# A recommendation tower: pair products in half bursts, two look-ups' second halves moved behind the first products, vectors stored in runs of two samples

### Which function is being tuned?

```python
ids = (512, 26)                                  # one id per sample and table
e = stack([tbl_f[ids[:, f]] for f in range(26)], axis=1)      # (512, 26, 128)
T = concatenate([r_dense[:, None, :], e], axis=1)             # (512, 27, 128)
Z = einsum('bnd,bmd->bnm', T, T)
z = Z[:, iu0, iu1]                               # 351 pairs above the diagonal
h = concatenate([z, r_dense], axis=1)            # (512, 479)
h = maximum(h @ W_top1 + b_top1, 0)              # (512, 512)
h = maximum(h @ W_top2 + b_top2, 0)              # (512, 256)
y = h @ W_top3                                   # (512, 1)
```

### What was edited?

- `vecs` keeps samples in runs of two: the two numbers of neighbouring samples lie side by side for each vector (`RUN = 2`), so that columns read for one sample are two elements apart.
- The last two look-ups handle the first 256 samples in the loop; their second halves (`rest`) come behind the first and second pair products.
- From the third half on, the products are issued in bursts of 32 matmuls, with quarters of a layer or a transpose between them, and the order of the stages on TensorE, DVE and ACT is another.
- At the start TensorE transposes the identity 8 and 10 times, with a result that nobody reads, the second id spread has a copy in a bank of its own, and the dense quarters of tile 0 stand behind the first four look-ups.
- Some groups of transposed vectors change engine between DVE and ACT (`SCALAR_GROUPS`), and `h2_sb` has two buffers.

```diff
-RUN = 1
+RUN = 2
...
-SCALAR_GROUPS = (0, 1, 3, 4, 6, 8, 10, 12, 14)
+SCALAR_GROUPS = (0, 1, 2, 3, 4, 6, 8, 13, 14)
+WARM = (8, 10)
...
-        h2_sb = sb("h2_sb", [P, N2, TILE])
+        h2_sb = sb("h2_sb", [P, 2, N2, TILE])
...
             def high_part(f, first, n):
                 for k in range(KH):
-                    if first == 0 and k in (0, KD // 2):
-                        pe.wait_ge(onehot_dve, 2 * f + (1 if k == 0 else 2))
-                    if first == 0 and k == KD:
-                        pe.wait_ge(onehot_act, f + 1)
+                    parts = f + (1 if f == NH - 1 and first else 0)
+                    if k in (0, KD // 2):
+                        pe.wait_ge(onehot_dve, 2 * parts + (1 if k == 0 else 2))
+                    if k == KD:
+                        pe.wait_ge(onehot_act, parts + 1)
...
+
+            def rest(f):
+                high_part(f, B // 2, B // 2)
+                low_part(f, B // 2, B // 2).then_inc(rest_ready, 1)
...
             def first_layer(t, i):
-                if i == 0:
-                    if t:
+                if t:
+                    if i < 2:
                         pe.wait_ge(h1_act, t)
-                    if t >= 2:
+                    else:
+                        pe.wait_ge(h1_dve, t)
+                        pe.wait_ge(h2_dve, t)
+                    if t >= 2 and i < 2:
                         pe.wait_ge(y_out, t - 1)
-                if i == 2 and t:
-                    pe.wait_ge(h2_dve, t)
-                if t:
                     dense_part(t, i)
-                if i == 0:
-                    lifted(2 * t + 2)
+                lifted(2 * t + 2)
                 last = pairs_part(t, i, range(SLOTS))
...
             def third_layer(t):
+                if 0 < t < LAST:
+                    pe.wait_ge(y_out, t)
...
+
+            def warm_up(n):
+                for _ in range(n):
+                    nc.tensor.transpose(turned[:, 0, 0:P], ident[:, :], ident[:, :])
+
+            pe.wait_ge(ident_ready, 1)
+            warm_up(WARM[0])
             pe.wait_ge(pick_ready, 1)
             spread_ids(0, early[:, 0, :])
             spread_ids(0, found[:, 1, :])
             spread_ids(1, early[:, 1, :])
-            pe.wait_ge(dense_in, 16)
-            pe.wait_ge(w1d_in, 16)
-            dense_part(0, 0)
-            dense_part(0, 1, start=False)
-            dense_part(0, 2)
-            dense_part(0, 3, start=False)
-            for f in range(NH - 1):
+            spread_ids(1, turned[:, 1, :])
+            warm_up(WARM[1])
+            for f in range(NH - 2):
                 look_up(f, B)
+                if f == 0:
+                    pe.wait_ge(dense_in, 16)
+                    pe.wait_ge(w1d_in, 16)
+                if f < N1:
+                    dense_part(0, f, start=f % 2 == 0)
                 if f >= 2:
                     turn(f - 2)
+            look_up(NH - 2, B // 2)
+            turn(NH - 4)
             look_up(NH - 1, B // 2)
-            turn(7)
             pe.wait_ge(dense_out, 1)
             pe.wait_ge(found_out, NH)
             dot_products(0)
-            high_part(NH - 1, B // 2, B // 2)
+            rest(NH - 2)
+            pe.wait_ge(onehot_dve, 2 * NH + 2)
             dot_products(1)
-            low_part(NH - 1, B // 2, B // 2).then_inc(rest_ready, 1)
-            dot_products(2)
+            rest(NH - 1)
+            pe.wait_ge(rest_out, 1)
+            dot_products(2, 0, PER // 2)
+            turn(7)
+            pe.wait_ge(w1_in, 16)
+            first_layer(0, 2)
+            dot_products(2, PER // 2, PER // 2)
             turn(8)
-            pe.wait_ge(w1_in, 16)
+            first_layer(0, 3)
+            turn(9)
+            pe.wait_ge(rest_out, 2)
+            dot_products(3, 0, PER // 2)
             first_layer(0, 0)
-            pe.wait_ge(rest_out, 1)
-            dot_products(3, 0, PER // 2)
             first_layer(0, 1)
             dot_products(3, PER // 2, PER // 2)
-            first_layer(0, 2)
-            turn(9)
-            first_layer(0, 3)
-            dot_products(4)
+            turn(10)
             pe.wait_ge(w2_in, 16)
             second_layer(0)
+            dot_products(4, 0, PER // 2)
+            turn(11)
             first_layer(1, 0)
-            turn(10)
+            dot_products(4, PER // 2, PER // 2)
             first_layer(1, 1)
+            turn(12)
+            dot_products(5, 0, PER // 2)
             first_layer(1, 2)
-            turn(11)
             first_layer(1, 3)
+            dot_products(5, PER // 2, PER // 2)
+            turn(13)
+            second_layer(1)
+            dot_products(6, 0, PER // 2)
             pe.wait_ge(small_in, 48)
             third_layer(0)
-            dot_products(5)
-            second_layer(1)
-            turn(12)
+            dot_products(6, PER // 2, PER // 2)
+            first_layer(2, 2)
+            turn(14)
             first_layer(2, 0)
+            dense_part(LAST, 0)
+            dot_products(7, 0, PER // 2)
             first_layer(2, 1)
-            turn(13)
-            first_layer(2, 2)
             first_layer(2, 3)
+            turn_last()
+            dot_products(7, PER // 2, PER // 2)
             third_layer(1)
-            dot_products(6)
             second_layer(2)
-            turn(14)
-            dense_part(LAST, 0)
-            dot_products(7)
+            late_dot_products(0, PER // 2)
+            lifted(2 * TILES)
+            pairs_part(LAST, 0, range(EARLY))
             third_layer(2)
             dense_part(LAST, 2)
-            turn_last()
-            lifted(2 * TILES)
-            pairs_part(LAST, 0, range(EARLY))
-            pairs_part(LAST, 2, range(EARLY))
-            late_dot_products()
+            late_dot_products(PER // 2, PER // 2)
             pe.wait_ge(y_out, LAST)
             dense_part(LAST, 1)
             dense_part(LAST, 3, start=False)
             pairs_part(LAST, 1, range(EARLY))
+            pairs_part(LAST, 2, range(EARLY))
             pairs_part(LAST, 3, range(EARLY))
             pe.wait_ge(late_dve, 1)
...
-            def one_hot(f):
-                if f:
-                    dve.wait_ge(distance_ready, f + 1)
-                else:
-                    dve.wait_ge(ids_spread, 1)
-                if f >= 2:
-                    dve.wait_ge(found_ready, f - 1)
+            def compare(f, first, n_samples):
                 n = KD // 2
                 for k in (0, n):
                     nc.vector.tensor_tensor(
-                        onehot[:, f % 2, k:k + n, :],
-                        early[:, f % 2, :].unsqueeze(1).to_broadcast([HP, n, B]),
...
                     ).then_inc(onehot_dve, 1)
+
+            def one_hot(f, n_samples):
+                if f >= 2:
+                    dve.wait_ge(distance_ready, f + 1)
+                    dve.wait_ge(found_ready, f - 1)
+                else:
+                    dve.wait_ge(ids_spread, 1 + 2 * f)
+                compare(f, 0, n_samples)
...
                                         hot_high[:, f % 2, :, :].bitcast(f32), ALU.subtract).then_inc(low_ready, 1)
 
+            def keep_rest(f, n):
+                dve.wait_ge(rest_ready, n)
+                copy(one_vector(HOT_AT[f], B // 2, B // 2),
+                     found[:, f % 2, B // 2:B].rearrange("p (n r) -> p n r", r=RUN)).then_inc(rest_out, 1)
...
@@ -532,36 +570,34 @@
             nc.vector.tensor_tensor(rows[:, :], ids_sb[:, 0, :], ids_sb[:, 1, :], ALU.add).then_inc(rows_ready, 1)
             dve.wait_ge(hot_rows_ready, 1)
             for f in range(NH):
-                one_hot(f)
-                if f in (6, 9):
-                    vectors(f - 4)
+                one_hot(f, B if f < NH - 1 else B // 2)
             dve.wait_ge(dense_in, 16)
             copy(one_vector(DENSE, 0, B), dense_sb[:, :].rearrange("p (n r) -> p n r", r=RUN)).then_inc(dense_out, 1)
+            compare(NH - 1, B // 2, B // 2)
+            vectors(5)
+            products(0)
+            keep_rest(NH - 2, 1)
+            products(1)
             vectors(7)
-            products(0)
-            products(1)
-            dve.wait_ge(rest_ready, 1)
-            copy(one_vector(HOT_AT[NH - 1], B // 2, B // 2),
-                 found[:, (NH - 1) % 2, B // 2:B].rearrange("p (n r) -> p n r", r=RUN)).then_inc(rest_out, 1)
+            keep_rest(NH - 1, 2)
             products(2)
-            products(3)
             vectors(9)
             dve.wait_ge(small_in, 48)
             hidden(0)
+            products(3)
+            vectors(10)
+            vectors(11)
+            second_hidden(0, range(N2))
             products(4)
-            second_hidden(0, range(N2))
-            vectors(11)
+            vectors(12)
             hidden(1)
             products(5)
             second_hidden(1, range(N2))
-            vectors(13)
+            products(6)
             hidden(2)
-            products(6)
+            late_vectors()
+            products(7)
```

(75 more changed lines are left out.)

### Where does the old version spend its time?

One profiled execution on the slowest core, in us unless ns is written; L12 is line 12 of the kernel. 1 busy time (PEld: TensorE's weight loads), 2 busy tenths in 40 slices (PEclk: granted clock), 3 DMA queues, 4 the chain that ended last, 5 costly groups with the idle time before them and its releaser, 6 DMA issues.

```text
span 117.9 us, 3915 instructions
## 1 busy us (share of the span) xinstructions
PE 98.2 (83%) x1675; PEld 84.7 (72%) x1675; DVE 79.8 (68%) x168; ACT 77.3 (66%) x189; POOL 67.2 (57%) x71
## 2 busy tenths in 40 slices
PE   0549999999999989978457996999998996754992
PEld 0248788888888767867346995899998996553990
DVE  4598799999999999992809939390464239350421
ACT  5597499999999999842808688175065229560522
POOL 2777767778778777777777777677671000000000
PEclk9999999999999999999999999999999999999999
DMA  3989572654759922112222212222121000000000
GB/s 61 329 308 387 191 222 57 218 152 118 217 129 434 363 60 67 26 43 65 51 50 72 50 50 67 49 53 65 45 63 35 0 6 0 6 0 6 0 6 1
DMA packets 4679, 12.14 MB, mean 103 GB/s; under 512 B 1707, under 2 KB 1835, under 8 KB 4534
## 3 DMA queue, kind: packets, MB, share of 16 engines
q1 hardware_dynamic: 2594, 7.68, 19.7%
q0 software_dynamic: 2048, 4.20, 13.0%
q10 hardware_dynamic: 20, 0.02, 0.1%
HBM read 11.89 MB, written 0.00 MB: 101 GB/s over the span
## 4 chain that ended last, share of the span: by engine, by line
PE 47%; DVE 30%; issue 12%; DMA 4%; ACT 4%; SPq 1%; DVEq 0%
DVE onehot L496 21%; PE layers L348 15%; DVE hot_low L502 7%; PE early L327 6%; PE found L327 5%; DMA w1d_sb<-w_dense 4%; PE layers L343 4%; PE found L273 4%; PE found L278 4%; PE turned L303 2%; ACT pairs L575 2%; PE layers L375 2%; DVE pairs L207 2%; PE found L478 2%; PE early L339 1%
## 5 line engine op out<-in xcount | busy, mean ns | idle before, releaser
L256 POOL DMA_INDIRECT gathered<-table,rows x64 | 66.4, 1038 | 20.8 <-issue 19.2
L496 DVE TENSOR_TENSOR onehot<-early,hot_rows 128x1536 fp32r<-128x1536 f32 x20 | 34.2, 1752 | 2.9 <-PE early L265 1.5
L273 PE MATMUL found<-onehot,hot_high 128*128 128x512 f32 (+1 forms) x88 | 23.2, 403 | 2.5 <-issue 1.7
L575 ACT ACTIVATE pairs<-early 32x80 f32<-32x80 f32 (+2 forms) x56 | 12.1, 217 | 13.9 <-PE early L327 9.3
L278 PE MATMUL found<-onehot,hot_low 128*128 128x512 f32 (+1 forms) x88 | 20.7, 377 | 0.3 <-DVE hot_low L502 0.3
L273 PEld LDWEIGHTS found<-onehot,hot_high 128*128 128x128 f32 x88 | 16.1, 201 | 6.2 <-issue 1.8
L348 PE MATMUL layers<-pairs,w1p_sb 128*128 128x128 f32 x150 | 19.5, 277 | 0.3 <-DVE pairs L214 0.3
L348 PEld LDWEIGHTS layers<-pairs,w1p_sb 128*128 128x128 f32 x150 | 18.0, 192 | 0.6 <-DVE pairs L214 0.5
L278 PEld LDWEIGHTS found<-onehot,hot_low 128*128 128x128 f32 x88 | 15.5, 188 | 3.8 <-DVE hot_low L502 0.5
L207 DVE COPY pairs<-early 32x80 f32<-32x80 f32 x32 | 7.5, 233 | 8.6 <-PE early L327 8.2
L582 ACT ACTIVATE distance<-early,hot_rows 128x512 f32<-128x512 f32 x18 | 11.8, 743 | 1.9 <-PE early L265 1.8
(11 more groups left out here) (60 smaller groups left out, 87.9 us busy)
## 6 DMA issues: line engine op xcount, KB each, us to landing
hot_sb<-hot_table SPq DMA_DIRECT2D x10, 512.0 KB, 3.8
w1p_sb<-w_pairs SPq DMA_DIRECT2D x1, 1280.0 KB
gathered<-table,rows POOLq DMA_INDIRECT x64, 3.1
w_sb<-w SPq DMA_DIRECT2D x1, 512.0 KB
dense_sb<-dense_t SPq DMA_DIRECT2D x1, 256.0 KB, 3.9
w1d_sb<-w_dense SPq DMA_DIRECT2D x1, 256.0 KB, 5.2
ids_sb<-ids_and_base SPq DMA_DIRECT2D x1, 64.0 KB, 1.9
hot_ids_sb<-hot_ids ACTq DMA_DIRECT2D x1, 20.0 KB
```

Source lines behind the costliest of these rows:

```text
L256: nc.gpsimd.indirect_dma_start(gathered[:, c, :], None, table, bass.IndirectOffsetOnAxis(rows[:, c:c + 1].bitcast(u32), 0),).then_inc(land ...
L273: nc.tensor.matmul(found[:, f % 2, first:first + n], hot_high[:, f % 2, k, :], onehot[:, f % 2, k, first:first + n], start=k == 0, stop=False)
L496: nc.vector.tensor_tensor(onehot[:, f % 2, k:k + n, :], early[:, f % 2, :].unsqueeze(1).to_broadcast([HP, n, B]), hot_rows[:, k:k + n].uns ...
L575: return nc.scalar.activation(dst, src, ACT.Copy)
```

### How fast was the old version?

| what | us |
|---|---|
| time, median of 3 runs | 121.99 |
| range of the 3 runs | 119.72 to 122.57 |
| time of the profiled execution | 120.02 |
| span of its profile | 117.9 |
| TensorE busy | 98.2 (83%) |
| VectorE (DVE) busy | 79.8 (68%) |
| ScalarE (ACT) busy | 77.3 (66%) |
| GpSimd (POOL) busy | 67.2 (57%) |

### Did it help?

New time over old: 0.9367, so faster.

The kernel takes 111.25 us (median of 10 runs, 111.18 to 112.01) against 120.66 us for the kernel before, measured beside it (median of 10). The ratio is 0.9367, 95% interval 0.9321 to 0.9413: 6.3% faster. The span of the profiled execution fell from 117.9 to 110.1 us; that execution of the changed kernel took 111.95 us, 0.7 above the median.

The account below looks back on a forecast made before the run. DVE was taken to bound the kernel before about 52 us, and the gathers to be the floor after the change. 93 us for the last transposes plus 13.9 plus 2.1 outside the span gave 109, taken as 109.5, range 105.5 to 115.

Parts of the forecast that it names:

- The look-up stage: Before about 52 us, bound by DVE: waits of 1.05 and 0.41 us, half a one-hot (1.7) and copies (1.1) go, about 4 us.
- TensorE would catch up with the gathers: Behind the look-ups, TensorE's last transposes, at 102.6 to 105.0 us before, would end at about 91.6, perhaps 93 us.
- the floor: GpSimd's gathers, one every 1.25 us, the last issued at 87.86 and landing at 91.0 us, limit the last transposes.
- the sum: 93 us for the last transposes plus 13.9 behind them gives 107; with 2.1 us outside the span, 109.
- What lies behind the last transposes: From the last transposes to the span's end: 12.9 us, less 1.6 of issue gap, plus 2.6 of lifting: 13.9.
- half bursts may remove the gap: In the late products, behind the last transposes: shorter bursts might remove an issue gap of 1.59 us.
- nearly every stage has its inputs ready: TensorE's new order behind the look-ups: few stages would wait for data, so TensorE catches up with the gathers.
- an unseen wait: Allowance for a wait the forecast could not see, place not given: 109 us was raised to 109.5.
- The way to the other side: Small matmuls reading columns two elements apart slow down, copies gain nothing, new waits arise: 123 us; slower by over 2%: 0.03.
- its 13 ns: Extra time assumed for each of 640 small matmuls reading columns two elements apart, in the case that gave 123 us.

### Why was the prediction right, and where its sizes were off?

**The main cause of the measured outcome** is that TensorE no longer runs out of instructions. The instruction stream comes in blocks of 256 (128 matmuls with their weight loads; read from the spacing of the gaps and from the instruction transfers ahead of them), and bursts of small matmuls used up a block faster than 3.55 us. The kernel before stood idle for 6.8 us in five such gaps, and the kernel after has none over 0.3 us. Six kernels line up with these gaps, and one does not:

| kernel | gaps of that kind | ratio to before |
|---|---|---|
| changed | 0 us | 0.937 |
| changed, with joined bursts | 1.9 | 0.942 |
| changed, with the look-up stage of before | 2.2 | 0.944 |
| changed, with both | 6.4 | 0.986 |
| before, with runs of two | 6.0 | 1.004 (medians) |
| before | 6.8 | 1 |
| before, with half bursts alone | 5.2 | 1.027 |

The last one lost its gain elsewhere: the bursts moved forward waited for data, and the granted clock then fell to its lower level (0.50) for a few microseconds twice, so that TensorE was busy for 101.9 us instead of 98.2. Half bursts help only in an order in which their inputs are there.

The changed kernel removes the gaps in two ways that partly stand in for each other: short bursts with longer matmuls between, and the held-back second half of a look-up, which puts 16 longer matmuls between the first two bursts. That the second way is the held-back half, and not another part of the new look-up stage, was argued and not tried by itself. Either the short bursts or the new look-up stage alone brings most of the gain; without both, 1.4% is left for the new order, the division of copies and the runs of two. That the interval of this rest, 0.973 to 0.998, nearly touches 1 leaves its size open. A mean effect cannot be given to one part: the short bursts are worth 4.8 us with the old look-up stage (5.3 in the span of the two profiled executions: 4.2 of gaps and 1.1 of waits for lifted products) and 1.45 us, not clear of noise, with the new one. The rise from 1.9 to 2.2 us of gaps is within what the intervals can't tell apart.

**The look-up stage** (predicted: about 4 us earlier, from two waits, half a one-hot and a group of copies). Measured: 4.3 us, 53.05 to 48.75. With that stage put back the kernel took 113.49 us, 2.2 more by the medians, with intervals that overlap (0.9315 to 0.9569 against 0.9321 to 0.9413). No wait for gathers was left in that run, so part of the earlier start had been spent on them; but the run also has a gap for instructions of 2.2 us and a lower clock (0.56 to 0.59) for some 3 us behind it, so what the 4.3 us are worth by themselves stays open.

**TensorE would catch up with the gathers, and these become the floor.** Right in kind: the changed kernel waits for gathered chunks at 69.4 to 71.8 and 75.2 to 77.7 us, and with half of the gathers left out it took 106.56 us, 4.7 less. At the last transposes it was 5.3 us ahead, and 3.7 of these arose in the two stretches. But the floor acts at 77 us and not at the last group, as the sum had it: the last transposes started at 93.86 without a wait for a DMA, since 16.5 us of TensorE's own work stand between. Predicted were 91.6 to 93 us for their end; measured 94.5. The last gather itself was issued at 88.88 us, 1.0 later than the 87.86 that the forecast took over from the kernel before.

**What lies behind the last transposes** (predicted 12.9 us, less a gap of 1.6, more 2.6 for lifting the last half: 13.9). This is the term that was mis-sized: it measured 110.1 - 94.5 = 15.6 us. The gap did go. But what the new order puts behind the transposes is TensorE's own work: the second half of the eighth products, a third layer, the second layer of tile 2 (2.05 us), another third layer and a dense quarter; by the two timelines 1.8 us more lie between the transposes and the first late product (3.1 instead of 1.3), and 2.5 us more, the gap left out, from there to the end, since a third layer, a dense quarter and two quarters of pair products now stand behind the first late product. 12.9 - 1.6 + 1.8 + 2.5 = 15.6. The lifting runs beside that work and holds TensorE back by about 0.1 us. Of the 10.5 us gained until the last transposes, 2.7 are given back here.

**The prediction treated the issue gaps as a side matter** ("half bursts may remove the gap", 1.6 us of the tail). Its step "nearly every stage has its inputs ready" explained the catching up by data; the runs show that 6.8 us of it were missing instructions. The sum came out near since it went by the floor of the gathers, whatever kept TensorE from reaching it before: 109.5 against 111.25 us. That is in part luck, as the main cause was not in it. The 1.5 us at the transposes and 1.7 us behind them are what it lacked in the span; 0.5 us added for an unseen wait covered part of that, and the median execution is 0.7 us shorter than the profiled one.

**The way to the other side** (columns two elements apart slow the small matmuls). It didn't come: a matmul of the products is recorded with 194 ns in the median instead of 192, while ACT's copy of 512 found columns fell from about 1165 to 644 ns. That copy was off the path: with runs of one put back the changed kernel took 111.71 us, and runs of two alone left the kernel before at 119.52 us against 119.08. The forecast multiplied its 13 ns by 640 matmuls; the trace has 1152 of them, so the same 13 ns would have come to 15 us and not 8.

**Not tried by itself:** the transposes of the identity at the start. The first high part took 2.24 us after and 3.45 before, but the next DVE one-hot no longer waits for it, and they were undone only together with the rest of the look-up stage.

### What carries over to other kernels?

Count instructions as well as microseconds: where an engine's instruction queue refills in blocks, look whether "issue" gaps are a fixed number of instructions apart, and put longer instructions between bursts so that no block lasts less than the refill, here 3.55 us for 256. Halve bursts only where the inputs of the half that moves forward are there. Check each "issue" gap for another engine's copy that ends just at its end, since that one is a wait for data and needs another order. Gains in front of a fixed stream of transfers do not add up: ask how much slack is left to it, and what moves behind its last item.

### What did the runs show of the hardware?

- Gaps in TensorE's stream stood 127 or 128 matmuls (256 instructions) apart, with a transfer of about 16 KB on the instruction queue ahead of each, and the starts behind neighbouring gaps at least 3.55 us apart (3.55 twice and 4.53 in the kernel before; 3.83 with its bursts halved, 3.73 with the look-up stage of before and joined bursts).
- Halving bursts alone made the kernel 2.7% slower: TensorE was busy for 3.2 of 6 us in 54 to 60 us, and the granted clock then fell to its lower level in 60 to 64 us (0.66, 0.50). In the profiled execution of the kernel before the clock stayed at 1.00 there. At a granted clock of 0.57 (74 to 76 us) ten matmuls took 2.22 us instead of 1.28. The Trainium skill ("TensorE: Matmul & The Clock Gate", Part 1) describes a gate on the clock that is set by how busy TensorE has been; the trace agrees, with these numbers.
- Writing single floats 132 bytes apart cost ACT 1165 ns for 128x512 against 644 ns in pairs; DVE's copy of 512 dense columns fell from 724 to 425 ns.
- GpSimd issued a gather every 1.25 us behind the look-ups, before and after. The waits for them cost more than the list shows: half of the gathers less made the kernel 4.7 us faster, against 2.6 us listed; 3.7 us of the 5.3 at the last transposes arose at the two groups that waited.
- A burst of 128 small matmuls took 1.83 us with gathers under way and 1.30 us with the last of half of them issued ahead of it, without a wait listed inside it; in the kernel before, 1.67 to 1.98 us while gathers ran and 1.29 us behind the last of them (at 100.61). The cause was not looked into.
